# State space scan on one core: argument matmuls from four row groups in every second token step, and the fourth pair's decay product on GpSimd

## The diff under test

Arguments: one call now fills four PSUM banks with 32 matmuls that go round the four row groups (before: two banks, 16 matmuls, two row groups in turn), once in every second step (before: once in each step, twice in the first of a chunk, none in the last). For the first chunk they still go by two row groups. The decays' ScalarE instructions follow, four at a time. The moving dt parts have two buffers instead of one.

State: the fourth pair's product with its decay goes from VectorE to GpSimd, in an instruction of 256 columns. VectorE multiplies pairs 0 and 1 (512 columns) and pair 2 (256), then adds the drive to pair 3, to pairs 0 and 1, and to pair 2. GpSimd's product of a step waits for the add of pair 3 in the step before and for the read-out of the step two before, which read the buffer that it writes. GpSimd's work of once a chunk is put behind products of certain steps, and C comes chunk by chunk from DRAM, since its former room now holds the state. Some small tiles move to other rooms.

```diff
-    "c_stat": 167936, "c_raw": 176192, "h": 180288, "gated": 188480, "gated_t": 189504, "xd_in": 190528, "zs_in": 191552,
+    "c_stat": 167936, "c_raw": 176192, "h": 176192, "dt_mov2": 184384,
...
-        STORES = 2 + PAIR + PARTS
+        STORES = 3 + PAIR + PARTS
...
-        dt_mov = at("dt_mov", [P, PAIRS * CH, DI // QD], BF16)
+        dt_movs = [at(n, [P, PAIRS * CH, DI // QD], BF16) for n in ("dt_mov", "dt_mov2")]
...
-        gated, gated_t = at("gated", [P, DI]), at("gated_t", [P, HALVES, P])
-        xd_in, zs_in = at("xd_in", [P, DI]), at("zs_in", [P, DI])
+        gated, gated_t = normed_t[:, 0:DI], normed_t[:, DI:2 * DI].rearrange("p (h d) -> p h d", h=HALVES)
+        xd_in, zs_in = (normed[:, 2 * n:2 * n + 2, :].rearrange("p a d -> p (a d)") for n in range(2))
+        c_in = y[:, 2, :].rearrange("p (q a t) -> p q a t", q=2, a=PAIRS)
...
-        def fills_by(tt):
-
-            return 2 * min(FILLS // 2, -(-FILLS // 2 * (tt + 1) // EARLY))
-
-        def fill_place(f):
-
-            two, n = divmod(f % FILLS, 2)
-            pair_of_groups, kb = divmod(two, FILLS // QD)
-            return 2 * pair_of_groups + n, kb
-
-        def fill_bank(f):
-
-            return f % 4
+        QUADS = FILLS // QD
+        def quads_by(tt):
+            return min(QUADS, tt // 2 + 1)
...
-            def fill_two(f):
-
-                c = f // FILLS
-                if f == 0:
+            def fill_quad(k):
+                c, kb = divmod(k, QUADS)
+                if k == 0:
                     pe.wait_ge(ss["a_moved"], AS_MOVED)
-                for dd in range(8):
-                    for n in range(2):
-                        dg, kb = fill_place(f + n)
-                        if dd == 0:
-                            if kb == 0:
-                                pe.wait_ge(ss[f"dt_in{dg // 2}"], 2 * 16 * PARTS * (c + 1))
-                            if f >= 4:
-                                pe.wait_ge(ss["decay"], f - 3 + n)
-                        rows = slice(QUAD * dg, QUAD * dg + ROWS_K)
-                        m = pe.matmul(bank[:, fill_bank(f + n), dd * 64:(dd + 1) * 64], a_stat[rows, kb * 8 + dd, :],
-                                  dt_mov[rows, :, kb * 8 + dd].rearrange("r (t a) -> r a t", a=PAIRS),
-                                      start=True, stop=True)
-                        if dd == 7:
-                            m.then_inc(ss["arg"], 1)
+                if kb == 0:
+                    pe.wait_ge(ss["dt_in"], QD * 16 * PARTS * (c + 1))
+                for of in ((0, 1), (2, 3)) if c == 0 else ((0, 1, 2, 3),):
+                    for dd in range(8):
+                        for dg in of:
+                            if k and dd == 0:
+                                pe.wait_ge(ss["decay"], QD * (k - 1) + dg + 1)
+                            rows = slice(QUAD * dg, QUAD * dg + ROWS_K)
+                            m = pe.matmul(bank[:, dg, dd * 64:(dd + 1) * 64], a_stat[rows, kb * 8 + dd, :],
+                                          dt_movs[c % 2][rows, :, kb * 8 + dd].rearrange("r (t a) -> r a t", a=PAIRS),
+                                          start=True, stop=True)
+                            if dd == 7:
+                                m.then_inc(ss["arg"], 1)
             def drive(s_):
...
-            for f in range(0, FILLS, 2):
-                fill_two(f)
+            for k in range(QUADS):
+                fill_quad(k)
...
-                    for k in range(fills_by(tt - 1) if tt else 0, fills_by(tt), 2):
-                        fill_two((c + 1) * FILLS + k)
+                    for k in range(quads_by(tt - 1) if tt else 0, quads_by(tt)):
+                        fill_quad((c + 1) * QUADS + k)
...
-            def decays(f):
-                c, k = divmod(f, FILLS)
-                act.wait_ge(ss["arg"], f + 1)
-                if k == 0:
+            def decays(k, dg):
+                c, kb = divmod(k, QUADS)
+                act.wait_ge(ss["arg"], QD * k + dg + 1)
+                if kb == 0 and dg == 0:
                     if c >= 2:
                         act.wait_ge(ss["h"], 2 * CH * (c - 1))
                     else:
                         for q in range(2):
                             act.wait_ge(ss[f"st_u{q}" if c else f"st{q}"], 16 * (PARTS if c else STORES) * 2)
-                dg, kb = fill_place(f)
-                k8 = dg * (FILLS // QD) + kb
+                k8 = dg * QUADS + kb
                 to = decay[c % 2].rearrange("p a t d u -> p (a t) (d u)")[:, :, 16 * k8:16 * (k8 + 1)].rearrange("p x (d u) -> p x d u", u=2)
-                act.activation(to, bank[:, fill_bank(f), :].rearrange("p (d x u) -> p x d u", d=8, u=2), ACT.Exp).then_inc(ss["decay"], 1)
+                act.activation(to, bank[:, dg, :].rearrange("p (d x u) -> p x d u", d=8, u=2), ACT.Exp).then_inc(ss["decay"], 1)
...
             def readers(c, half):
                 lo = 8 * half
+                if half == 0:
+                    pool.wait_ge(ss["c_in"], 16 * (c + 1))
                 for b in range(PAIR):
                     n = slice(b * N_STATE, (b + 1) * N_STATE)
-                    at_ = c * CH + lo
                     if c or half or b:
                         pool.wait_ge(ss["cs"], 4 * c + 2 * half + b)
-                    pool.tensor_copy(c_diag[n, lo:lo + 8, :, b * CH], c_raw[n, :, at_:at_ + 8].rearrange("p a t -> p t a"))\
+                    pool.tensor_copy(c_diag[n, lo:lo + 8, :, b * CH], c_in[n, c % 2, :, lo:lo + 8].rearrange("p a t -> p t a"))\
                         .then_inc(ss["cs"], 1)
+            def rates(c):
+                pool.wait_ge(ss["t_var"], c + 1)
+                pool.tensor_tensor(t_rstd[:, :], t_var[:, :], minus_half[:, 0:1], ALU.pow).then_inc(ss["t_rstd"], 1)
             def finish(c):
-                pool.wait_ge(ss["t_var"], c + 1)
-                pool.wait_ge(ss["cs"], 4 * min(c + 1, NCH - 1) + 4)
-                pool.tensor_tensor(t_rstd[:, :], t_var[:, :], minus_half[:, 0:1], ALU.pow).then_inc(ss["t_rstd"], 1)
                 if c == 0:
                     pool.wait_ge(ss["x_moved"], XS_BACK)
                 pool.wait_ge(ss["t_norm"], c + 1)
             pool.wait_ge(ss["c_zero"], 1)
             pool.wait_ge(ss["c_raw"], GROUPS)
             pool.wait_ge(ss["u_steps"], u_step(GROUPS - 1, "round2"))
+            def decay_pair(s_):
+                c, tt = divmod(s_, CH)
+                if s_ == 0:
+                    pool.wait_ge(ss["chain"], CHAIN * GROUPS + 1)
+                if tt == 0:
+                    pool.wait_ge(ss["decay"], QD * QUADS * (c + 1))
+                if s_ >= 2:
+                    pool.wait_ge(ss["y"], s_ - 1)
+                if tt in (0, 3, 15):
+                    pool.wait_ge(ss["cs"], 4 if c == 0 and tt < 15 else 4 * c + (2 if tt == 0 else 4 if tt == 3 else 6 if c + 1 < NCH else 4))
+                if s_:
+                    pool.wait_ge(ss["h3"], s_)
+                pool.tensor_tensor(hstate[:, s_ % 2, 3, :], hstate[:, (s_ + 1) % 2, 3, :], decay[c % 2][:, 3, tt // 2, :, tt % 2], ALU.mult)\
+                    .then_inc(ss["ah3"], 1)
             readers(0, 0)
-            for c in range(NCH):
-                if c:
+            readers(0, 1)
+            for s_ in range(SEQ):
+                c, tt = divmod(s_, CH)
+                decay_pair(s_)
+                if c and tt == 2:
                     pool.wait_ge(ss["y"], CH * c)
-                readers(c, 1)
-                if c:
+                    pool.wait_ge(ss["ah3"], s_ + 1)
+                    readers(c, 1)
+                if c and tt == 10:
+                    rates(c - 1)
+                if c and tt == 12:
                     finish(c - 1)
-                if c + 1 < NCH:
+                if c + 1 < NCH and tt == 14:
                     pool.wait_ge(ss["y"], CH * c + 8)
-                    if c:
-                        pool.wait_ge(ss["t_add"], c)
+                    pool.wait_ge(ss["ah3"], s_ + 1)
                     readers(c + 1, 0)
+            rates(NCH - 1)
...
+            for n in range(2):
+                dve.wait_ge(ss[f"st{n}"], 16 * STORES * 2)
             dve.memset(hstate[:, 1, :, :], 0.0).then_inc(ss["chain"], 1)
             dve.wait_ge(ss["chain"], CHAIN * GROUPS + 1)
                 c, tt = divmod(s_, CH)
                 if tt == 0:
-                    dve.wait_ge(ss["decay"], FILLS * (c + 1))
+                    dve.wait_ge(ss["decay"], QD * QUADS * (c + 1))
                 if s_ >= 2:
                     dve.wait_ge(ss["y"], s_ - 1)
-                for n in range(2):
-                    of = slice(2 * n, 2 * n + 2)
+                for n, of in enumerate((slice(0, 2), slice(2, 3))):
                     if s_:
                         dve.wait_ge(ss["h"], 2 * s_ - 1 + n)
                     dve.tensor_tensor(hstate[:, s_ % 2, of, :], hstate[:, (s_ + 1) % 2, of, :], decay[c % 2][:, of, tt // 2, :, tt % 2], ALU.mult)\
                        .then_inc(ss["ah"], 1)
```

(38 more changed lines are left out.)

## What the kernel has to compute

```python
def _ssm_forward(x, W_in, conv_w, conv_b, W_x, A_log, dt_bias, D, W_out):
    ...
    x_conv = jax.nn.silu(jnp.transpose(xc, (0, 2, 1)))
    ssm = x_conv @ W_x
    Bm = ssm[..., :d_state]
    Cm = ssm[..., d_state:2 * d_state]
    dt = jax.nn.softplus(ssm[..., -1:] + dt_bias)
    A = -jnp.exp(A_log)
    ...
    def step(h, inp):
        xt, Bt, Ct, dtt, det = inp
        ...
        A_bar = jnp.exp(A[None] * dtt[:, :, None])
        h = A_bar * h + dtt[:, :, None] * Bt[:, None, :] * xt[:, :, None]
        yt = jnp.einsum('bdn,bn->bd', h, Ct)
        return (h, yt)
    ...
    y = y + D * x_conv
    y = y * jax.nn.silu(z)
    return y @ W_out
```

## Baseline

| what | value |
|---|---|
| median of 3 runs | 2284.3 us (2277.98 to 2286.63) |
| the profiled execution, its own time and its span | 2287.12 us, 2285.3 us |
| TensorE busy | 1997.3 us (87%) |
| VectorE busy | 1430.2 us (63%) |
| ScalarE busy | 897.7 us (39%) |
| GpSimd busy | 190.5 us (8%) |
| the token loop: first and last start of L1569 | 1349.0 to 2015.8 us |

### Its profile

How to read it: one execution, slowest core, us unless ns; L and a number is a source line. 1 busy time by engine, 2 the same in 40 slices (tenths; PEclk the granted TensorE clock), 3 DMA queues, 4 the chain that set the end, 5 groups by cost and what they waited for, 6 DMA issues and landing times.

```text
span 2285.3 us, 41622 instructions
## 1 busy us (share of the span) xinstructions
PE 1997.3 (87%) x15732; PEld 1258.9 (55%) x15732; DVE 1430.2 (63%) x3744; ACT 897.7 (39%) x1526; POOL 190.5 (8%) x203
## 2 busy tenths in 40 slices
PE   4899897878876777899998549999999999979997
PEld 3577674555554555577675335444444444337776
DVE  5646446666576554332325739999999999943332
ACT  2444333444432343434433544444444444223332
POOL 1400000000001000000002410001001000000000
PEclk8899997888987888899999755555555555569999
DMA  5000021221202223000001541112111211200000
GB/s 179 1 1 0 0 61 40 61 61 23 84 0 61 62 61 66 23 1 0 0 1 49 150 86 43 41 44 45 41 47 40 48 42 43 79 31 5 5 5 5
DMA packets 172384, 93.33 MB, mean 41 GB/s; under 512 B 89312, under 2 KB 166032, under 8 KB 171408
## 3 DMA queue, kind: packets, MB, share of 16 engines
q1 hardware_dynamic: 171432, 91.08, 16.2%
q10 hardware_dynamic: 816, 0.39, 0.1%
HBM read 68.09 MB, written 22.96 MB: 40 GB/s over the span
## 4 chain that ended last, share of the span: by engine, by line
PE 47%; issue 26%; DVE 17%; DMA 5%; SPq 3%; POOL 2%; ACT 1%; DVEq 0%; POOLq 0%; ACTq 0%
PE bank L876 11%; PE bank L859 9%; PE bank L1296 6%; PE bank L1266 5%; DVE arena L1576 4%; PE bank L1282 4%; DVE arena L1569 3%; DVE arena L539 3%; DMA arena<-k_scr 2%; DMA arena<-arena 2%; PE bank L506 2%; PE bank L621 1%; SPq L778 1%; PE bank L1216 1%; PE bank L574 1%
## 5 line engine op out<-in xcount | busy, mean ns | idle before, releaser
L876 PEld LDWEIGHTS bank<-arena 128*128 128x128 f32 x3520 | 422.1, 198 | 56.6 <-issue 39.2
L876 PE MATMUL bank<-arena 128*128 128x128 f32 x3520 | 428.4, 282 | 16.1 <-DVE y L1094 14.5
L1402 ACT ACTIVATE arena<-bank 128x512 f32<-128x512 f32 x512 | 275.5, 596 | 372.0 <-PE bank L1266 371.5
L859 PE MATMUL bank<-normed_t,arena 128*128 128x512 f32 x896 | 412.3, 609 | 5.5 <-DVE arena L1023 4.4
L1569 DVE TENSOR_TENSOR arena<-arena 128x512 f32<-128x512 f32 x512 | 328.0, 681 | 37.5 <-ACT arena L1402 27.6
L1091 DVE SCALAR_TENSOR_TENSOR y<-bank,gates,y 128x128 f32<-128x128 f32 x480 | 135.1, 344 | 330.3 <-PE bank L876 327.9
L1576 DVE TENSOR_TENSOR arena<-bank,arena 128x512 f32<-128x512 f32 x512 | 328.0, 681 | 18.1 <-PE bank L1282 15.7
L1266 PEld LDWEIGHTS bank<-arena 18*128 18x128 bf16 x4096 | 200.6, 115 | 227.9 <-ACT arena L1402 150.1
L1266 PE MATMUL bank<-arena 18*128 18x64 bf16 x4096 | 264.5, 281 | 42.4 <-DMA arena<-dtp_scr 41.4
L1296 PE MATMUL bank<-arena 128*32 128x256 f32 x2048 | 276.8, 634 | 0.8 <-DVE arena L1576 0.8
L859 PEld LDWEIGHTS bank<-normed_t,arena 128*128 128x128 f32 x896 | 168.1, 195 | 187.7 <-issue 177.5
(11 more groups left out here) (282 smaller groups left out, 1940.5 us busy)
## 6 DMA issues: line engine op xcount, KB each, us to landing
arena<-q_scr SPq DMA_DIRECT2D x48, 192.0 KB
arena<-k_scr SPq DMA_DIRECT2D x48, 192.0 KB
arena<-dtp_scr SPq DMA_DIRECT2D x192, 48.0 KB
arena<-up_scr SPq DMA_DIRECT2D x128, 72.0 KB
arena<-bp_scr SPq DMA_DIRECT2D x128, 36.0 KB
arena<-in_f_up SPq DMA_DIRECT2D x2, 2048.0 KB
arena<-in_f_down SPq DMA_DIRECT2D x2, 2048.0 KB
q_scr<-arena SPq DMA_DIRECT2D x8, 384.0 KB, 2.5
```

What stands on the lines that cost most here:

```text
L859: pe.matmul(bank[:, u % 4, :], up[:, u * P:(u + 1) * P], normed_t[:, :], start=True, stop=True)\
L876: m = pe.matmul(bank[:, 4 + i % 2, t_ * D:(t_ + 1) * D], hidden(k, i, f, slice(t_ * P, (t_ + 1) * P)), down[:, (h0 + f) * D:(h0 + f + 1) * ...
L1402: act.activation(to, bank[:, fill_bank(f), :].rearrange("p (d x u) -> p x d u", d=8, u=2), ACT.Exp).then_inc(ss["decay"], 1)
```

## Forecast, written ahead of the run

The prediction took VectorE to set the pace of the token loop, with TensorE nearly full too. Its terms, -54 - 5 + 47 + 2, came to about -10 us, hence 2274 us, with 2240 to 2315 us holding it 8 times in 10.

## Timing with the edit

Change in run time: +3.6%.

The changed kernel takes 2361.7 us (median of 4 runs, 2358.97 to 2365.48) against 2281.1 us for the kernel before (4 runs): a ratio of 1.0355, 95% interval 1.0321 to 1.0389. The forecast was 2274 us, with 2240 to 2315 us.

The account below looks back on a forecast made before the run.

Parts of the forecast that it names:

- four row groups should keep the 32 matmuls within the new step: Token loop, TensorE: a fill's 32 matmuls over four row groups were to fit in the new step of about 2.19 us.
- VectorE sets the pace: Token loop: VectorE, nearly full like TensorE, was taken to set the step, its adds starting again every 2.41 us.
- a new step of 2.19 us: Token loop: VectorE's two wide and three narrow instructions need 2.19 us, 0.21 us less a step, 54 us over 256 steps.
- GpSimd's product gives 47 us of the 54 back: Token loop: GpSimd's product ends 0.37 us late behind VectorE's products in every second step, costing 47 of the 54 us saved.
- The first step of a chunk, worth 5 us: Each chunk's first step: TensorE's heavy load, after which VectorE idled 0.39 us, goes, saving 5 us.
- 2 us for the last exps: End of a chunk: the exps of its last four banks may cost 2 us more.
- The other side, 2320 us: Token loop: GpSimd's product 0.7 us late in half the steps or more costs 90 us or more; 2320 us; slower 0.32.

## Looking back

### Why the prediction was wrong

**Main cause.** The kernel became 80 us slower because half of the dt loads, which bring what the arguments' matmuls read, now come too late. Every fill reads all four row groups, from a chunk's first step on, while SyncE still issues the loads of the last two groups behind the drive loads that the chunk's last step releases. In 14 chunks TensorE waited for them, 102.8 us in all (150.2 us of waits in the changed kernel, of which 47.4 us stay when the loads are early), with the next drive behind it in order, and VectorE's adds behind that drive. With the dt loads issued a quarter of a chunk earlier, and nothing else changed, the kernel took 2270.2 us in place of 2361.7 us; VectorE's idle time behind the drive fell from 104.0 to 11.3 us. The loss against the kernel before is smaller than this because the rest of the change shortened the loop: 666.8 us before, 650.6 us with the loads early. With the fourth product back on VectorE and the loads left late it took 2359.6 us, so the part on GpSimd is no cause.

**The step that failed: "four row groups should keep the 32 matmuls within the new step".** The fill was judged by its matmuls alone. They did fit: 32 took 1.05 us, in a step of 2.2 us. Going round four row groups in place of two and then two was worth 9.6 us, 2270.2 against 2279.8 us, both with early loads. What was not asked is when their operands arrive. The kernel before had a row that tells: six loads issued at 1606.41 us, in the very stretch in which the chunk's first fill ran (from 1606.60 us) without waiting, since that fill read two groups only. The diff had the other half: one semaphore in place of two, all four groups behind it, and an issue loop left alone. The sum had no term for the wait, and the late loads were worth +91.5 us.

**"VectorE sets the pace", a new step of 2.19 us.** Right as a floor: with the early loads undisturbed steps are 2.20 us long from adds to adds, against 2.40 us in the kernel before, worth 51 us over 256 steps where 54 us were forecast. But only 61 of 199 steps between 1400 and 1900 us were undisturbed. The mean was 2.52 us, against 2.59 us in the kernel before. In the changed kernel itself, with the loads late, it was 2.92 us.

**GpSimd's product gives 47 us of the 54 back.** The size was near, the way was not. I expected its product to be held back behind VectorE's in every second step, and VectorE's adds to wait for it. With the loads early the adds never waited for it. In 38 of 199 steps both ran at once and both were stretched: GpSimd's from 0.74 to 1.24 us, VectorE's two from 1.01 to 1.56 us. With the steps in which they overlap in part, and with GpSimd's other work of a chunk, VectorE's products are 0.17 us a step longer over all, 44 us in 256 steps; 0.03 us a step more of VectorE's idle time, 7 us, comes on top. The Trainium skill, in "GPSIMD Engine Reference", section "8. Key points", says that GpSimd shares its SBUF interfaces with VectorE and contends with instructions that have two SBUF inputs. The trace agrees: beside VectorE's adds, which have one input in PSUM, GpSimd's product kept its 0.74 us, and beside the products with two inputs in SBUF it took 1.24 us. Moving the product was worth 7 us in the forecast and nothing when measured: 2270.2 us with it, 2269.7 us without it, both with early loads.

**The first step of a chunk, worth 5 us, and 2 us for the last exps.** The first step was sized nearly right, and others were left out. In the kernel before the products behind a chunk's first fills started 2.88 us apart, against 2.40 us in an undisturbed step, 7 us over 15 chunks. With early loads and no product on GpSimd it is 2.40 us there too. What the sum left out lies in the middle of the chunk, where VectorE waits for a read-out that comes late: that step took 3.39 us before and 2.98 us after, 6 us over 15 chunks, and the two steps around it gained another 5 us. In all, this kernel's loop is 16.5 us shorter than the one before (666.8 to 650.3 us); the median time is 10 us shorter, ratio 0.9958 (0.9944 to 0.9971). What takes the other 6 us back is not shown. The 2 us for the exps was not measured by itself.

**The other side, 2320 us.** The reason given for a slower kernel was again GpSimd, so the range ended at 2315 us for a mechanism that had no part in the loss. Without the late loads the time would have come within 4 us of the forecast, 2270.2 us against 2274 us, but in part by luck: the cost of GpSimd's product was of the expected size by another way, and the gain in the middle of the chunk was in no term.

### What to carry to other kernels

When a change merges two waits into one, or lets an instruction read more of a buffer at once, take the latest of its operands and look where the queue issues that transfer: compare the issue's start with the new moment of need, in the trace of the kernel before. A load that nobody waits for may be late already, and hidden only by the order of use. And before work is moved from VectorE to GpSimd, look at which VectorE instructions it will run beside. Here it was free beside those that read PSUM; where one event released it together with products that read SBUF twice, both were stretched, and the gain was gone.

### What was not expected of the hardware

Contention between GpSimd and VectorE cost either side in turn. In the kernel before, GpSimd's add of 128 columns took 1.44 us in place of 0.45 us and VectorE's products kept their 1.28 us for two. In the kernel with the early loads the same add, again 0.16 us behind the start of VectorE's products, took 0.84 us, and the products, 768 columns in place of 1024, went from 1.01 to 1.27 us. With both starting within 0.05 us of each other, these products went from 1.01 to 1.56 us and GpSimd's of 256 columns from 0.74 to 1.24 us.

One instruction at a time, the trace with the early loads shows where that time goes:

```profile
1608.06 0.69 DVE L1592 TENSOR_TENSOR arena<-arena 128x512 f32<-128x512 f32 x1 [0.16 <-PE bank L1291]
1608.10 1.24 POOL L1480 TENSOR_TENSOR arena<-arena 128x256 f32<-128x256 f32 x1 [2.41 <-PE bank L1291]
...
1608.66 0.96 DVE L1592 TENSOR_TENSOR arena<-arena 128x256 f32<-128x256 f32 x1
```

VectorE's first product, under way 0.04 us ahead, keeps its 0.69 us. GpSimd's ends 0.59 us after it. VectorE's second product, 0.41 us long when undisturbed, ends only 0.28 us after GpSimd's. So here the two seem to take turns by whole instructions. The opposite order is there too: in 25 steps of the loop GpSimd's product has begun 0.34 us ahead of VectorE's first, and it keeps its 0.74 us while VectorE's takes 0.94 us in place of 0.67 us. What stays open is who comes next when both wait: GpSimd's add got in behind one product of VectorE with the early loads (0.84 us), and behind two in the kernel before (1.44 us).
